# Four layers on 128x256 states: the residual stays in its PSUM bank, and the second FFN bias is added by TensorE

### Which function is being tuned?

```python
h = s4d_kernel(...)                          # 128 token rows of each item
h = concatenate([h, txt], axis=1)            # 256 rows x 1024 an item
x = layernorm(h) @ Win.T + bin               # 256 x 128 an item: the state of the layers
for l in range(4):
    y = silu(layernorm(x, ln1_w[l], ln1_b[l]))
    x = x + sconv(y, ...)[...].real * sc_lin[l]          # "mix"
    y = layernorm(x, ln2_w[l], ln2_b[l])
    x = x + silu(y @ W1[l].T + b1[l]) @ W2[l].T + b2[l]  # "hidden", then "back"
h = h + layernorm(x, lnl_w, lnl_b) @ Wout.T + bout
h = h + ffn_with_top2_low_rank_experts(layernorm(h))     # 1024 -> 1024
```

### What does the change do?

The bank `c_ps` is no longer restarted. The products of mix and back sum onto what is in it (`start=False`, by the helper `sum_onto`), so both copies to `hc` and the identity product ahead of the mix are gone. The bias `b2` is split once into two fp32r parts, after unit 0's convolution on VectorE, and ahead of each return TensorE adds it to the bank in two fp32r products with an identity that ScalarE has rounded to fp32r. The three new arrays lie in parts of `x_hi` and `x_lo` that the last phase fills later.

```diff
+        b2_hi, b2_lo = (x_lo[:, 1, half(k)].rearrange("p (l d) -> p l d", l=DEPTH) for k in range(2))
+        ident_r = x_hi[:, 1, 0:P]
...
-            def copy_first(u):
-                dve.wait_ge(var_made[0], u + 1)
-                dve.wait_ge(centered[0], u + 1)
-                dve.tensor_copy(hc[:, u % BATCH], c_ps[u % BATCH]).then_inc(copied[0], 1)
-
-            def copy_second(u):
-                dve.wait_ge(var_made[1], u + 1)
-                dve.wait_ge(centered[1], u + 1)
-                if u == 0:
-                    dve.wait_ge(weights_made, 1)
-                dve.tensor_tensor(hc[:, u % BATCH], c_ps[u % BATCH], b2_row[:, u // BATCH].unsqueeze(1).to_broadcast([P, CH, P]),
-                                  ALU.add).then_inc(copied[1], 1)
+            def split_bias():
+
+                dve.wait_ge(weights_made, 1)
+                dve.tensor_copy(b2_hi, b2_row[:]).then_inc(b2_hi_made, 1)
+                dve.wait_ge(b2_hi_made, 1)
+                dve.tensor_tensor(b2_lo, b2_row[:], b2_hi.bitcast(F32), ALU.subtract).then_inc(b2_lo_made, 1)
...
                 if first_leads(i):
-                    if one >= BATCH:
-                        copy_first(one)
                     normalize(0, one)
                 if two is not None:
-                    copy_second(two)
                     normalize(1, two)
                 if not first_leads(i):
-                    if one >= BATCH:
-                        copy_first(one)
                     normalize(0, one)
...
                     dve.tensor_tensor(conv, gain[:, part], rot[:, part, l], ALU.mult).then_inc(conv_made, 1)
+                if i == 0:
+                    split_bias()
...
             act.activation(warm[:], ident[:, 0:1], ACT.Silu)
+            act.activation(ident_r, ident[:], ACT.Copy).then_inc(ident_r_made, 1)
...
-            def state_before_mix(u):
-                pe.wait_ge(xn_made[0], u + 1)
-                if u >= BATCH:
-                    pe.wait_ge(copied[0], u - BATCH + 1)
-                add_state(u % BATCH, False)
+                pe.matmul(c_ps[u], ident[:], hc[:, u], start=True, stop=True).then_inc(centered[0], 1)
+
+            def sum_onto(b, c, x, w):
+
+                return pe.matmul(c_ps[b][:, c], x, w, start=False, stop=True, skip_group_check=True)
...
-            def state_before_back(u):
+            def bias_of_back(u):
                 pe.wait_ge(xn_made[1], u + 1)
-                pe.wait_ge(copied[1], u + 1)
-                add_state(u % BATCH, False)
+                if u == 0:
+                    pe.wait_ge(ident_r_made, 1)
+                    pe.wait_ge(b2_lo_made, 1)
+                for part in (b2_hi, b2_lo):
+                    pe.matmul(c_ps[u % BATCH], ident_r, part[:, u // BATCH].unsqueeze(1).to_broadcast([P, CH, P]),
+                              start=False, stop=True, skip_group_check=True)
...
                     hidden(two, range(2))
                     turn_normal(0, one)
                     hidden(two, range(2, FC))
                     back(two)
-                    state_before_mix(one)
```

More of the change, by code:

```diff
@@ L905, in layers_and_experts @@
         conv_made = sem(ctx, "conv_made")
-        copied = [sem(ctx, f"copied{n}") for n in (1, 2)]
+        b2_hi_made = sem(ctx, "b2_hi_made")
+        b2_lo_made = sem(ctx, "b2_lo_made")
+        ident_r_made = sem(ctx, "ident_r_made")
         y2_made = sem(ctx, "y2l_made")
@@ L1337, in _ @@
             normalize(0, UNITS)
-            copy_second(UNITS - 1)
             normalize(1, UNITS - 1)
@@ L1531, in keep_clock @@
                     pe.matmul(banks[:, bank, SEQ:SEQ + P], ident[:], ident[:], start=True, stop=True)
-            def add_state(b, last):
-                return pe.matmul(c_ps[b], ident[:], hc[:, b], start=True, stop=last)
             def first_of(u):
-                add_state(u, True).then_inc(centered[0], 1)
-            def state_before_mix(u):
-                pe.wait_ge(xn_made[0], u + 1)
-                if u >= BATCH:
-                    pe.wait_ge(copied[0], u - BATCH + 1)
-                add_state(u % BATCH, False)
+                pe.matmul(c_ps[u], ident[:], hc[:, u], start=True, stop=True).then_inc(centered[0], 1)
+            def sum_onto(b, c, x, w):
+                return pe.matmul(c_ps[b][:, c], x, w, start=False, stop=True, skip_group_check=True)
             def center_mix(u):
@@ L1551, in center_mix @@
                     for c in range(CH):
-                        mm = pe.matmul(c_ps[u % BATCH][:, c], conv[:, c * P:(c + 1) * P], center_sc[:, u // BATCH], start=False,
-                                       stop=(part == 1 and c == CH - 1))
+                        mm = sum_onto(u % BATCH, c, conv[:, c * P:(c + 1) * P], center_sc[:, u // BATCH])
                 mm.then_inc(centered[1], 1)
@@ L1595, in back @@
                     for c in range(CH):
-                        mm = pe.matmul(c_ps[u % BATCH][:, c], s[:, j, c * P:(c + 1) * P], w2c[:, l, j], start=False,
-                                       stop=(j == FC - 1 and c == CH - 1))
+                        mm = sum_onto(u % BATCH, c, s[:, j, c * P:(c + 1) * P], w2c[:, l, j])
                 if js[-1] == FC - 1:
@@ L1725, in _ @@
                     turn_normal(0, one)
-                    state_before_mix(one)
                     if two is not None:
                         turn_normal(1, two)
-                        state_before_back(two)
+                        bias_of_back(two)
                         if i == 2:
@@ L1759, in _ @@
             turn_normal(1, UNITS - 1)
-            state_before_back(UNITS - 1)
+            bias_of_back(UNITS - 1)
             output(0)
```

### What did one profiled run look like?

The page is one execution under the profiler, slowest core; times in us unless marked ns, Lnnn a source line. Parts: engine busy times, 40 slices in busy tenths (PEclk is TensorE's granted clock), DMA queues, the critical chain, the costliest instruction groups (busy, mean ns, idle before and its releaser), DMA issues.

```text
span 215.4 us, 3468 instructions; the slowest of 8 cores (212.8 to 215.4 us)
## 1 busy us (share of the span) xinstructions
PE 179.3 (83%) x1110; PEld 155.8 (72%) x1110; DVE 140.5 (65%) x319; ACT 120.5 (56%) x308; POOL 126.9 (59%) x211
## 2 busy tenths in 40 slices
PE   0045599989996976988898898999999999999994
PEld 0044499888985865966776676788888888888882
DVE  0899999898975653776766687577555824824502
ACT  2899876979753584887887878754330030012000
POOL 3775999999986589497557588353192400410400
PEclk9999559999999997999999999999999999999999
DMA  4797000000000790045643000000002002001102
GB/s 83 138 309 269 2 2 3 0 0 3 0 0 0 170 313 21 6 136 142 225 138 135 0 0 5 0 0 2 3 0 97 0 3 97 0 0 51 50 0 97
DMA packets 4385, 13.45 MB, mean 62 GB/s; under 512 B 912, under 2 KB 1296, under 8 KB 4112
## 3 DMA queue, kind: packets, MB, share of 16 engines
q1 hardware_dynamic: 4368, 13.24, 20.2%
HBM read 11.14 MB, written 2.10 MB: 61 GB/s over the span
## 4 chain that ended last, share of the span: by engine, by line
PE 45%; POOL 10%; issue 6%; ACT 3%; DVE 2%; POOLq 0%; DVEq 0%; ACTq 0%
PE banks L1624 26%; PE banks L1584 5%; PE banks L1596 4%; POOL wf L1045 4%; POOL l_rstd L1040 3%; PE banks L1667 2%; PE banks L1552 2%; PE banks L1651 2%; ACT squares L1363 2%; PE banks L1562 1%; DVE xn L1140 1%; POOL rotation_products L105 1%; PE banks L1665 1%; PE banks L1535 1%; ACT y2l L1390 1%
## 5 line engine op out<-in xcount | busy, mean ns | idle before, releaser
L1624 PE MATMUL banks<-wf,x_hi 128*128 128x512 f32 x128 | 36.4, 400 | 0.0
L740 PE MATMUL k_ps<-xs,ys 128*128 128x128 f32 (+1 forms) x256 | 32.5, 290 | 2.4 <-POOL ys L386 1.5
L740 PEld LDWEIGHTS k_ps<-xs,ys 128*128 128x128 f32 x256 | 31.8, 206 | 3.2 <-issue 3.1
L1070 POOL TENSOR_TENSOR row<-row,kT 128x1024 f32<-128x1024 f32 x4 | 9.6, 2405 | 37.7 <-DVE conv_im L1214 37.7
L1624 PEld LDWEIGHTS banks<-wf,x_hi 128*128 128x128 f32 x128 | 23.3, 189 | 5.1
L1040 POOL TENSOR_TENSOR l_rstd<-var,minus_half 128x2 f32<-128x2 f32 x18 | 12.6, 702 | 18.1 <-ACT squares L1363 17.8
L1624 PE MATMUL banks<-wf,x_lo 128*128 128x512 f32 x64 | 20.8, 396 | 0.0
L1584 PE MATMUL banks<-y2l,w 128*128 128x256 f32 x64 | 17.9, 416 | 3.3 <-ACT y2l L1390 3.1
L1584 PEld LDWEIGHTS banks<-y2l,w 128*128 128x128 f32 x64 | 12.0, 206 | 7.7 <-ACT y2l L1390 4.8
L386 POOL TENSOR_TENSOR ys<-w_im,n 128x512 f32<-128x512 f32 x16 | 17.1, 1070 | 0.7
L1363 ACT ACTIVATE squares<-banks,eps_part 128x128 f32<-128x128 f32 x36 | 12.9, 367 | 6.3 <-PE banks L1596 3.3
(11 more groups left out here) (223 smaller groups left out, 437.3 us busy)
## 6 DMA issues: line engine op xcount, KB each, us to landing
wf_raw<-in_experts SPq DMA_DIRECT2D x6, 708.0 KB, 6.5
out<-row SPq DMA_DIRECT2D x8, 256.0 KB, 2.0
w_raw<-in_experts SPq DMA_DIRECT2D x2, 708.0 KB, 4.7
row<-in_txt SPq DMA_DIRECT2D x2, 512.0 KB, 8.0
w<-in_w_t SPq DMA_DIRECT2D x1, 1024.0 KB, 11.3
w_raw<-in_w_n SPq DMA_DIRECT2D x1, 1024.0 KB, 13.0
kT<-in_row_bias SPq DMA_DIRECT2D x2, 512.0 KB, 9.1
win_sb<-in_win_n SPq DMA_DIRECT2D x1, 512.0 KB, 5.2
```

Of the source, the lines that this page charges most:

```text
L740: mm = pe.matmul(to, y[:, r, part, h:h + 2].rearrange("p h b c -> p (h b c)"), x[:, r, h:h + heads].rearrange("p h b a -> p (h b a)"), sta ...
L1624: mm = pe.matmul(dst[:, half(h)], x, w, start=(start and k == 0), stop=(stop and k == 2))
```

### What were the times without the change?

| | before |
|---|---|
| median of 3 runs | 217.17 us (216.91 to 217.21) |
| the profiled execution's own time | 217.26 us |
| its span, slowest core | 215.4 us |
| spans of the eight cores | 212.8 to 215.4 us |
| mean granted TensorE clock of the cores | 0.968, one at 0.976, one at 0.984 |
| busy: PE, DVE, ACT, POOL | 179.3, 140.5, 120.5, 126.9 us |
| L1535, identity products of the state | x36, 10.9 us busy |

### Faster or slower?

The edit cost 1.3% of the run time.

| | before | after |
|---|---|---|
| ratio of the times | 1 | 1.0134 (95%: 1.0089 to 1.0178), slower by 1.3% |
| that is, on 217.2 us | 217.2 us | about 220.1 us |
| spans, profiled execution | 212.8 to 215.4 us | 215.8 to 217.3 us (cores 0 to 5) |

The change made the kernel slower by about 2.9 us.

A forecast was written before the change was run, and what follows sets the result against it. It took a chain of short steps round the engines to bound the layers, with PE waiting, and PE alone from 138.9 us. Gains of 0.4 + 0.15 + 0.15 - 0.15, about 0.55 us, gave 216.6 us, range 215.6 to 217.7.

The forecast's parts named there:

- The copies on VectorE give nothing: Layers, DVE: six plain and eight biased copies, 0.42 us each, run while POOL makes the power; removal gains nothing directly.
- The products ahead of the mix are not on the path in most units: Layers, PE: eight identity products, 0.43 us each, mostly end before the convolution is there; no gain in most units.
- 0.4 us gained in unit 1: Unit 1, 88.90 us: the 0.43 us identity product ahead of the mix stands on the chain; removal gains 0.4 us.
- 0.15 us gained in the last return: Last return, 139.34 us: the identity product on the chain becomes two one-pass products of 0.24 to 0.30 us; gains 0.15.
- The further 0.15 us expected of the same exchange in unit 1: Unit 1 at half clock: replacing the return's identity product by two one-pass products gains about 0.15 us more.
- 0.1 to 0.2 us lost on GpSimd beside the bias split: Near 79 us: the new bias split on DVE may slow POOL's rotations by 0.1 to 0.2 us.
- The clock as the way to a slower end: PE, with less work: one more 2 us half-clock stretch costs some 1 us, giving 217.8 us; chance of slower 0.20.

### Why was the prediction wrong?

Forecast were 216.6 us, in a range of 215.6 to 217.7; the ratio of 1.0134 makes it about 220.1. The main cause of the 2.9 us loss is TensorE's clock. The change removes an identity product of 0.43 us behind the first turn of an even unit and shortens the next one to 0.23. Between that turn and the hidden products TensorE is then busy for 1.11 us of 2.04 instead of 1.59, and on five of six cores the granted clock falls from 1.00 (2.4 GHz) to 0.50 (1.2 GHz) about when the hidden products run, on core 3 0.7 us after their start. These took 3.13 us there instead of 1.99, and unit 6 took 8.71 us instead of 7.05. With idle products in place of the removed work and everything new kept, the kernel took 217.33 us, a ratio of 1.0014. With them in the even units alone no core fell in the profiled execution and the ratio was 1.0029; in the odd units alone all eight fell and the kernel took 220.0 us.

The Trainium skill says in "TensorE: Matmul & The Clock Gate", section "A second HAM failure mode: psum-queue depth-cycling", that short idle times between groups of matmuls, when frequent, are enough to make the clock move between half and full. This trace agrees in part: the idle times ahead of the fall were only 0.75, 0.28 and 0.65 us. But the kernel before had 0.75 and 0.45 us in the same place and kept its clock, so short idle times alone did not bring the fall.

Point by point:

- **The copies on VectorE give nothing.** Right. They ran beside the power on GpSimd. Units 2 to 5, with all copies gone, took 30.31 us on core 3 against 30.24.
- **The products ahead of the mix are not on the path in most units.** Right as a reading of the chain, and the reason why nothing offset the loss. But the forecast stopped there and took a product off the path to be free to remove. It held the clock up.
- **0.4 us gained in unit 1.** Found only in part. On a core whose clock did not fall in unit 1, the time from the power ahead of it to the last one in it was 8.91 us before (79.64 to 88.55) and 8.91 after (80.54 to 89.45). On two cores with the same 3.4 us of half clock as before it was 9.86 and 9.87 us against 10.06 to 10.30, a gain of 0.2 to 0.4. On three cores, core 3 among them, the half clock lasted 6.8 us, and the unit took 10.81 to 10.97: there the gain is more than lost.
- **0.15 us gained in the last return.** The two fp32r products took 0.23 us, just under the 0.24 to 0.30 forecast, but nothing came of it. (The further 0.15 us expected of the same exchange in unit 1 cannot be told apart from the 0.4 us above.) From the second turn there to the hidden products it was 2.42 us on core 2 in both kernels (136.26 to 138.68, and 139.24 to 141.66): TensorE now waits for the low part of the output's input, which ScalarE and VectorE make. That wait was not priced.
- **0.1 to 0.2 us lost on GpSimd beside the bias split.** Right in kind, too small. The rotation products took 1.92 us instead of 1.48, and the next norm came 0.44 us later. With only the bias turned into fp32r products the same 1.92 us appeared, and that kernel took 218.47 us; with only the mix changed it was 1.47. TensorE idled longer ahead of unit 1 (2.69 us instead of 2.24 on core 3). The doubled half-clock stretch there, 0.76 us on core 3, appeared only in kernels with the split, on 9 of their 38 profiled cores; that the idle time is its cause is not shown. The Trainium skill says in "SBUF — State Buffer", section "SBUF: two separate sides", that VectorE operations with two SBUF inputs or in a 2-port mode contend with GpSimd for a shared port pair. The 1.92 us against 1.48, beside a VectorE subtraction of two SBUF inputs, agrees.
- **The clock as the way to a slower end, at 0.20 and some 1 us.** This is the step that failed: the clock was named and then left out of the sum, with too small a chance and too small a price. One fall costs 1.66 us, not 1.0. The forecast took half of the 2 us of half clock from 84 to 86 us, but on that core, core 0, the clock was down from 83.2 to 86.6 us, 3.4 us, and half of that is 1.7. TensorE's hidden products and the mix behind them are the path of an even unit, so nearly all of it came through. And the slowest of eight cores sets the time: with only the mix's identity product and copy removed, one core fell in the profiled execution and it took 219.48 us, though seven cores kept 213.3 to 214.9. The chance ought to have been that of any core falling.

The parts account for core 3: 0.44 + 0.76 + 0.07 + 1.66 = 2.9 us, less 0.12 for an earlier start of the layers, against 2.8 in its span. That this is also the 2.9 us of the kernel's time is partly luck: the slowest core of the profiled execution was only 1.9 us longer than before, and those of the two executions behind the ratio, at 218.3 and 218.7 us, were not traced.

Left open: why core 2 kept its clock in unit 6 with the same work as its neighbours, and why with only the mix changed one core fell and seven did not. With only the bias changed no core fell in the profiled execution, but that was the fastest of four (217.79 us, the others up to 218.99), so falls in the others are not ruled out. The split away from GpSimd's rotations was not tried.

### What carries over to other kernels?

TensorE work that no wait follows is not free to remove in a stretch where the engine already waits: look at how busy it is between two waits, price a fall by the whole time that a trace of the kernel shows the clock down and not by one window of it, and take the chance that any one core falls. When such work goes, keep its place filled with products that serve no result, in the same stretch: here a fill of about the same size in the neighbouring units did not help.

### What did the runs show of the hardware?

- The clock does not simply follow the amount of work missing. Leaving out the idle products ahead of the first turn, which made its idle time 1.43 us instead of 0.75, brought no core down (ratio 1.0020), while taking 0.48 us of work (1.59 to 1.11) from the stretch behind it brought five of six cores down.
- Cores that run the same program at the same busy times need not fall together: with only the mix changed it was one of eight in the profiled execution.
- A fall cost the same wherever it came: even units with one took 8.71 to 8.74 us instead of 7.05, on every fallen core of the change. In unit 1 the half clock lasted either 3.4 or some 6.8 us.
- Beside two VectorE operations of 0.49 and 0.81 us, GpSimd's four products took 0.44 us longer in sum, on every core of every kernel that has them (1.92 us against 1.48). That is less than the two operations' own length.
